# Four MLP edits and 16 of 28 head gathers of the full attentions as transfers from SBUF to SBUF

### Which function is being tuned?

```python
# layer 0
x = x + g * window_attention(ln(x) * (1 + sc) + sh)      # windows of 128 rows, rolled by 64
x = x + g * topk_cross_attention(ln(x) * (1 + sc) + sh)  # 16 of 64 keys
x = x + g * ((silu(a) * b) @ w_m2 + b_m2)                # a, b = h @ w_m1 + b_m1, 1024 each
# layer 1
x = x + cross_attention(...)
# layers 2 and 3, each:
q, k, v = split((ln(x) * (1 + sc) + sh) @ W_qkv + b_qkv)
attn = softmax(einsum('bhqd,bhkd->bhqk', q, k) * scale)   # all 512 keys
x = x + g * (einsum('bhqk,bhkd->bhqd', attn, v) @ W_proj + b_proj)
x = x + cross_attention(ln(x))                            # 64 keys
h = gelu((ln(x) * (1 + sc2) + sh2) @ W_mlp1 + b_mlp1)
x = x + g2 * (h @ W_mlp2 + b_mlp2)
```

### What was edited?

- Of the heads' gathers of the full attentions, those of the upper 8 heads (channel half c = 1), and for lane 1's queries of the first full attention those of all heads, are done by transfers from `q_parts`/`k_parts` in SBUF to `Qs`/`Ks` in SBUF: 8 stacks of 6 transfers (3 copies, 2 sides), on the sync engine's queue. They stand for 16 gathers. The columns of the projection's weights and biases are permuted on the host so that a transfer reads one run of partitions; `Qs` and `Ks` are laid out by lane first. The rows of ones in `Ks` for the moved groups are written by GpSimd.
- MLP inputs: the transposed input goes to two PSUM banks; ScalarE makes the high part (`hH`) as before, and VectorE the full value (`hT`), which was ScalarE's, and then the low part as before. Only the first stage of the up products has to see the high part alone, the others wait for the low part also.
- MLP gates: in the MLPs of layers 2 and 3 the gate is multiplied into the second weights by GpSimd, and no longer by VectorE into the result.
- Each GpSimd piece of the low part of MLP weights is two instructions of half the size.
- The tables of offsets for the scheduler are other ones throughout, and fillers stand elsewhere: 152 in `KEEP_BUSY` and 14 in `WARM_UP`.

```diff
--- before
+++ after
 MR = STACK + 2
+COPIES = {"q": (0, 0, 1), "k": (0, 1, 0)}
...
+GATED_DOWN = ("mlp2", "mlp3")
...
+
+
+def moved_by_dma(u, w, c):
+
+    return c > 0 or (u, w) == (1, "q")
...
                 for t in range(TT):
                     who = ("out", si, u, t)
                     for i in range(DOWN):
                         last = i == DOWN - 1
-                        add(who if last else ("down", si, u, t, i), "out mlp" if last else "down",
+                        add(who if last else ("down", si, u, t, i),
+                            ("out gated" if name in GATED_DOWN else "out mlp") if last else "down",
                             needs=[("up", si, u, m) for m in down_blocks(i) if m % step == 0] +
                             ([("down", si, u, t, i - 1)] if i else []), at_last=[("bias", si, u)] if last else [],
                             takes=[("bank", who, 0)], leaves=[("bank", who, -1)] if last else [])
...
             add(("selectors", si), "selectors", needs=free)
+        add(("ones rows", si), "ones rows", needs=free)
         for u in range(LANES):
             for w in projected(si, u)[:-1]:
+                for c in range(CH):
+                    if moved_by_dma(u, w, c):
+                        add(("stack", si, u, w, c), "stack", needs=[(w, si, u), ("ones rows", si)])
                 for g in range(GROUPS):
+                    if moved_by_dma(u, w, GH * g // HC):
+                        continue
                     who = ("gather", si, u, w, g)
                     add(who, "gather", needs=[(w, si, u), ("selectors", first_full)] + free, takes=[("bank", who, 0)],
                         leaves=[("bank", who, 1)])
...
         for n, (u, g) in enumerate(core_units(s)):
             for m in range(PAIRS * TT):
                 raw, pair = ("raw maxima", si, u, g, m), [("maxima", si, u, g, r, m) for r in range(SIDES)]
-                needs = [("gather", si, v, w, g) for v, w in [(u, "q"), *((v, "k") for v in range(LANES))]] + \
+                needs = [("stack", si, v, w, GH * g // HC) if moved_by_dma(v, w, GH * g // HC) else ("gather", si, v, w, g)
+                         for v, w in [(u, "q"), *((v, "k") for v in range(LANES))]] + \
...
-        Qs = in_arena("Qs", [P, GROUPS, LANES, PAIRS, L], F32R, 0)
-        Ks = in_arena("Ks", [P, GROUPS, PAIRS, SEQ], F32R, 0, lane_bytes)
+        Qs = in_arena("Qs", [P, LANES, GROUPS, PAIRS, L], F32R, 0)
+        Ks = in_arena("Ks", [P, LANES, GROUPS, PAIRS, L], F32R, 0, lane_bytes)
+        stacks = {"q": Qs, "k": Ks}
...
                     for r in range(SIDES):
                         rows_ = slice(r * GH * TT, (r + 1) * GH * TT)
-                        sp.dma_start(Qs[r * SIDE + STACK:r * SIDE + MR, g, u].rearrange("s j q -> s (j q)").bitcast(F32),
+                        sp.dma_start(Qs[r * SIDE + STACK:r * SIDE + MR, u, g].rearrange("s j q -> s (j q)").bitcast(F32),
                                      nmT[rows_, n % 2, :]) \
                             .then_inc(load_max[u][g].sem, load_max[u][g].mark((name, r)))
+                if what == "stack":
+                    u, w, c = k
+                    ld = load_stack[u, w, c]
+                    if w == "k":
+                        sp.wait_ge(pool.sem, pool.at(("ones rows", name)))
+                    else:
+                        sp.wait_ge(vector.sem, vector.all_of(("x", last_mlp(si), v, t) for v in range(LANES)
+                                                             for t in range(TT)))
+                    sp.wait_ge(scalar.sem, scalar.at(("high", name, u, w, c)))
+                    for copy, low in sorted(enumerate(COPIES[w]), key=lambda part: part[1]):
+                        if low:
+                            sp.wait_ge(vector.sem, vector.at(("low", name, u, w, c)))
+                        for r in range(SIDES):
+                            into = stacks[w][r * SIDE + copy * D:r * SIDE + (copy + 1) * D, u]
+                            sp.dma_start(into.rearrange("d g j q -> d (g j q)")
+                                         [:, c * HC // SIDES * L:(c + 1) * HC // SIDES * L].bitcast(F32),
+                                         parts[w][r * SIDE:(r + 1) * SIDE, low, c, u * L:(u + 1) * L]) \
+                                .then_inc(ld.sem, ld.mark((name, copy, r)))
...
+                if what == "gate down":
+
+                    w = place[name]["w2"]
+                    gp.wait_ge(load_v[si].sem, load_v[si].at((name, 0)))
+                    gp.wait_ge(scalar.sem, scalar.at(("gate", s["gate"])))
+                    gp.tensor_tensor(w, w, gates[:, GATES.index(s["gate"]), :].unsqueeze(1).broadcast_to([P, MC, C]),
+                                     ALU.mult).then_inc(pool.sem, pool.mark(("down gated", name)))
...
-                    src = ident[:, :].rearrange("p (h d) -> p h d", d=D)
+                    src = ident[:, :].rearrange("p (r d n) -> p n r d", r=SIDES, d=D)
                     for which, copies in picks.items():
                         for j in copies:
-                            gp.tensor_scalar(pick[:, pick_of[which], :, j, :], src, 0.0, None, ALU.add) \
+                            gp.tensor_scalar(pick[:, pick_of[which], :, j, :].rearrange("p (n r) d -> p n r d", r=SIDES),
+                                             src, 0.0, None, ALU.add) \
+                if what == "ones rows":
+
+                    gp.wait_ge(vector.sem, vector.all_of(("x", last_mlp(si), u, t) for u in range(LANES)
+                                                           for t in range(TT)))
+                    gp.memset(Ks[:, :, GROUPS // CH:].bitcast(F32), 1.0) \
+                        .then_inc(pool.sem, pool.mark(("ones rows", name)))
...
-                    gp.tensor_tensor(wL[:, a_:b_], wM[:, a_:b_], wH[:, a_:b_].bitcast(F32), ALU.subtract) \
+                    mid = (a_ + b_) // 2
+                    gp.tensor_tensor(wL[:, a_:mid], wM[:, a_:mid], wH[:, a_:mid].bitcast(F32), ALU.subtract)
+                    gp.tensor_tensor(wL[:, mid:b_], wM[:, mid:b_], wH[:, mid:b_].bitcast(F32), ALU.subtract) \
                         .then_inc(pool.sem, pool.mark(("weights split", name) if k[0] == len(pieces) - 1 else
                                                       ("weights low", name, a_)))
...
+                    second = cols(bank_of["second", what, si, u, z], CH) if kind in MLP else None
                     act.wait_ge(tensor.sem, tensor.at(("turned", name, u, z)))
                     if s["ln"][1] is not None:
                         made_by, event = mod_event(max(s["ln"][1:]))
                         act.wait_ge(made_by.sem, made_by.at(event))
                     if kind in MLP:
-                        for c in range(CH):
-                            modulate(hH[:, u, c, ts], src[:, c, ts], s["ln"], c, ("h high", name, u, z, c))
+                        modulate(hH[:, u, 0, ts], src[:, 0, ts], s["ln"], 0, ("h high", name, u, z, 0))
+                        modulate(hH[:, u, 1, ts], second[:, 0, ts], s["ln"], 1, ("h high", name, u, z, 1))
+                        continue
                     for c in range(CH):
                         modulate(hT[:, u, c, ts], src[:, c, ts], s["ln"], c, ("h", name, u, z, c))
...
                     if a_ == 16 * C:
+                        if name in GATED_DOWN:
+                            act.wait_ge(pool.sem, pool.at(("down gated", name)))
                         act.wait_ge(load_v[si].sem, load_v[si].at((name, 0)))
                         if not last_core_values(si):
...
-                if s["gate"] is not None and s["kind"] in MLP:
+                if s["gate"] is not None and s["kind"] in MLP and name not in GATED_DOWN:
                     tmp = ht[:, u, t]
                     dve.tensor_tensor(tmp, out_, gates[:, GATES.index(s["gate"]), :], ALU.mult) \
                         .then_inc(vector.sem, vector.mark(("branch", name, u, t)))
...
-                if what == "turn in":
+                if what == "low":
                     u, z = k
                     ts = slice(z * L // cuts(s), (z + 1) * L // cuts(s))
-                    dve.wait_ge(scalar.sem, scalar.at(("h", name, u, z, CH - 1)))
+                    src = cols(bank_of["turn in", si, u, z], CH)
+                    second = cols(bank_of["second", "turn in", si, u, z], CH)
+                    made_by, event = mod_event(max(s["ln"][1:]))
+                    dve.wait_ge(made_by.sem, made_by.at(event))
+                    dve.wait_ge(tensor.sem, tensor.at(("turned", name, u, z)))
+                    for c, pad in enumerate((src, second)):
+                        dve.wait_ge(scalar.sem, scalar.at(("h high", name, u, z, c)))
+                        dve.tensor_scalar(hT[:, u, c, ts], pad[:, 0, ts], modulation(s["ln"][1], c),
+                                          modulation(s["ln"][2], c), ALU.mult, ALU.add) \
+                            .then_inc(vector.sem, vector.mark(("h", name, u, z, c)))
```

(97 more changed lines are left out.)

447 lines of the change are left out of this document (241 added, 206 removed), and 528 rows, old and new, of tables (AHEAD, AHEAD_ALONE, KEEP_BUSY).

### What does the profiler show before the change?

One profiled execution on the slowest core, in us unless ns is written; L12 is line 12 of the kernel. 1 busy time (PEld: TensorE's weight loads), 2 busy tenths in 40 slices (PEclk: granted clock), 3 DMA queues, 4 the chain that ended last, 5 costly groups with the idle time before them and its releaser, 6 DMA issues. The chain is left out here.

```text
span 399.5 us, 8889 instructions; the slowest of 8 cores (394.3 to 399.5 us)
## 1 busy us (share of the span) xinstructions
PE 364.8 (91%) x3129; PEld 286.5 (72%) x3129; DVE 271.0 (68%) x929; ACT 241.5 (60%) x526; POOL 138.5 (35%) x186
## 2 busy tenths in 40 slices
PE   7998979887899998898999999998999999988886
PEld 6985766665799997787764555676899865457676
DVE  2255649999967988644799994647786499334364
ACT  1399993475483345495547888645651667934460
POOL 3603575799734304676000002024403162011030
PEclk9699998899999999999999999999999999999999
DMA  7997850400002102304000000040300600000000
GB/s 179 250 239 267 250 212 3 134 3 0 2 0 83 52 2 82 143 1 130 4 3 2 4 2 2 2 133 3 117 16 2 224 2 1 4 2 0 2 2 26
DMA packets 8879, 25.83 MB, mean 65 GB/s; under 512 B 930, under 2 KB 4484, under 8 KB 7556
## 3 DMA queue, kind: packets, MB, share of 16 engines
q1 hardware_dynamic: 8836, 25.27, 20.6%
HBM read 24.90 MB, written 0.26 MB: 63 GB/s over the span
## 5 line engine op out<-in xcount | busy, mean ns | idle before, releaser
L1512 POOL TENSOR_SCALAR rstd<-mv 128x1 f32<-128x1 f32 x36 | 8.5, 236 | 165.9 <-DVE mv L1843 164.5
L1999 DVE TENSOR_REDUCE nm<-pad 128x1 f32<-128x512 f32 x96 | 59.3, 682 | 3.9 <-PE pad L2348 3.7
L1745 ACT ACTIVATE pr<-pad 128x512 f32<-128x512 f32 x96 | 51.0, 596 | 12.4 <-PE pad L2370 12.1
L1575 POOL TENSOR_TENSOR wL<-wM,wH 128x1024 fp32r<-128x1024 f32 x14 | 33.4, 2386 | 25.5 <-ACT wH L1723 25.4
L2039 PE MATMUL pad<-ident 128*128 128x128 f32 x238 | 37.7, 303 | 4.0 <-POOL ident L1447 1.7
L2096 PE MATMUL pad<-hT,wA 128*128 128x256 f32 (+1 forms) x152 | 35.8, 383 | 2.6 <-ACT hT L1590 1.2
L2039 PEld LDWEIGHTS pad<-ident 128*128 128x128 f32 x238 | 33.3, 212 | 6.5 <-ACT O L1688 1.9
L2096 PEld LDWEIGHTS pad<-hT,wA 128*128 128x128 f32 x152 | 27.6, 197 | 8.1 <-ACT hT L1590 2.0
L2166 PE MATMUL pad<-ident,pr 128*128 128x128 f32 x176 | 25.7, 278 | 6.5 <-ACT pr L1671 2.9
L1945 DVE TENSOR_REDUCE mx<-pad 128x8 f32<-128x512 f32 (+1 forms) x36 | 23.5, 681 | 11.6 <-PE pad L2155 9.8
L1677 ACT ACTIVATE pT<-pad 128x512 f32<-128x512 f32 x44 | 25.3, 630 | 9.5 <-PE pad L2166 9.4
(11 more groups left out here) (155 smaller groups left out, 897.2 us busy)
## 6 DMA issues: line engine op xcount, KB each, us to landing
mod_late<-in_modulations SPq DMA_DIRECT2D x4, 1024.0 KB, 16.1
wM<-in_L_xcond_w_m SPq DMA_DIRECT2D x1, 2048.0 KB, 16.7
wM<-in_L_xcond_W_mlp SPq DMA_DIRECT2D x2, 1024.0 KB, 8.0
wM<-in_L_xcond_fc_w SPq DMA_DIRECT2D x2, 1024.0 KB, 8.2
mod_early<-in_modulations SPq DMA_DIRECT2D x1, 1792.0 KB, 16.0
wM<-in_L_xcond_w_m SPq DMA_DIRECT2D x1, 1024.0 KB, 18.9
wA<-in_L_xcond_w_qkv SPq DMA_DIRECT2D x1, 768.0 KB, 8.4
wA<-in_L_xcond_W_qkv SPq DMA_DIRECT2D x1, 768.0 KB, 5.3
```

Of the source, the lines that this page charges most:

```text
L1575: gp.tensor_tensor(wL[:, a_:b_], wM[:, a_:b_], wH[:, a_:b_].bitcast(F32), ALU.subtract) \
L1745: act.activation(pr[:, pr_slot[who], :], whole(bank_of[who]), ACT.Exp, scale=SCALE) \
L1999: dve.tensor_reduce(nm[:, n % 2, r, m:m + 1], whole(bank_of[what, si, u, g, r, m]), AX.X, ALU.max, negate=True).then_inc(vector.sem, vecto ...
```

### What were the times without the change?

| | |
|---|---|
| time, median of 3 runs | 403.51 us (403.0 to 405.26) |
| the profiled execution: time, span of its slowest core | 401.63 us, 399.5 us |
| spans of the 8 cores | 394.3 to 399.5 us |
| granted TensorE clock, mean of a core | 0.981 to 1.000 |
| busy on the slowest core: TensorE, VectorE, ScalarE, GpSimd | 364.8, 271.0, 241.5, 138.5 us |
| filler matmuls of the tables `KEEP_BUSY` and `WARM_UP` | 114 and 11 |

### What happened to the run time?

The edit cost 3.9% of the run time.

The changed kernel takes 419.67 us, median of 4 runs (418.7 to 421.31), against 404.38 us for the kernel before (4 runs, 403.0 to 405.85). The ratio is 1.0394 with a 95% interval of 1.0336 to 1.0453: the change makes the kernel 4% slower.

What follows compares the result with a forecast made beforehand. The prediction took TensorE to set the pace nearly everywhere, with VectorE as full in the full attentions. It summed 403.5 - 5 (gathers) - 1.5 (end) - 2 (earlier MLPs) + 1 (transfer waits) = 396.0 us, range 389.5 to 402.0.

Steps and rivals of the forecast that it cites:

- some 2 us at the starts of the earlier MLPs: Starts of the MLPs before the last: the same edit as at the end gains some 2 us.
- inputs come from two engines that overlap: Last MLP: high and full input versions come from two overlapping engines, not ScalarE alone; part of 1.5 us gained.
- the 3.5 that the prediction booked for the MLPs: MLPs: 1.5 us gained at the end of the last one and some 2 us at the starts of earlier ones.
- I count half of the 10.5 us as gained: Full attentions: 16 of 28 gathers leave TensorE, 10.5 us of its work; half, 5 us, counted as gained.
- New waits for transfers, 1 us: Full attentions: waits for the transfers take back about 1 us, as mostly only heads used later are moved.
- The end of the last MLP: Last MLP: overlapping input engines and no gate multiplications of 0.43 and 0.42 us gain 1.5 us.
- The 1.37 us from which the prediction started: Last MLP: length of the VectorE chain that follows the making of the high and full inputs.
- The strongest other way: Full attentions: 48 transfers land late, TensorE stops 3 us per lane, clock falls, 407 us; chance of slower 0.10.

### Why was the prediction wrong?

**Main cause.** The prediction said 396.0 us and faster; the kernel takes 419.67 and is slower. The largest cause that one edit shows is a pause: the change let the first up stage of each MLP lane start before the low part of its input was made, though the last third of that stage reads it. TensorE works in order, so it stood inside the stage, 1.74 us in one case, with ready work of the other lane behind it. Idle time ahead of the matmuls that read the low part rose from 1.2 to 6.8 us, and the five first up stages grew from 9.9 to 17.0 us. With those matmuls fed from the high part, nothing else changed, the five took 8.2 us, the kernel went from 416.75 to 409.57 us on the same chip, its least disturbed core from 403.8 to 395.0 us, and a fall of the clock near 280 us that all eight cores had was gone from all. The second part of the loss lies in the two full attentions: on that least disturbed core they took 7.2 us more than in the kernel before (394.3 us in all), 5.8 also without the pause. The other stages together gained from the change once the pause was out.

**The first failed step: "some 2 us at the starts of the earlier MLPs" and "inputs come from two engines that overlap".** The prediction booked a gain just where the pause is. It read the chain at the end, where the input is needed at once, and carried it over "by the same edit" to the MLPs in the middle. There the gap between input and matmuls had been filled with attention work; the change removed that filling with one condition in the list of needs. The two engines also overlap less than was booked: the diff has VectorE wait for ScalarE's high part of each half of the channels before it makes the full value. On one timeline the high part took 274.74 to 275.75 and the full value began at 276.58. Without the pause the stretches that end with an MLP did gain at full clock: 27.84 us against 29.20 in layer 0, 45.30 against 46.79 in layer 2 (with the cross attention before it), 15.62 against 17.29 in layer 3, together 4.5 us (each is the time between the last additions into x of two stages, on cores at clock 1.000). The first cross attention, in which the first MLP starts, lost 1.2 us. Of the net 3.3 us, 1.7 are only the wait for the low part, which that kernel leaves out; so about 1.6 us are left of the 3.5 that the prediction booked for the MLPs.

**The second failed step: "I count half of the 10.5 us as gained".** The gathers, 16 of 28, fell from 18.3 to 7.8 us, so the size was right; none of it was gained. In the kernel before, the first 18 reductions of the first full attention stand in a row with 0.18 us of idle VectorE in 12.72 us: VectorE sets the pace there. From the first maxima pass to the first shifted scores the kernel before took 11.41 us in the first full attention and 11.07 in the second; the changed one took 13.43 (with 3.4 us of half clock in it) and 12.52, with 34 and 46 filler matmuls between, where there were 18 and 6. Without the pause, and at full clock, the second full attention took 51.8 us against 49.3, and the first 81.6 against 78.3. With the order of work kept and only the gathers turned into transfers, the second attention took 30.84 us from its first maxima pass to its last shifted scores, for 30.88 before, though TensorE was busy 2.4 us less in it. The prediction had both halves of this in its hands, that VectorE sets the pace and that fillers take the gathers' place, and they give zero.

**A term put at nothing: the row of ones.** GpSimd now writes ones for the moved groups, 1.8 us, between the statistics of two tiles. In the kernel with only the gathers turned into transfers TensorE stood 1.81 us behind it in the second full attention, and the clock fell there to half for 3.4 us. In the changed kernel without the pause the same write (303.83 us, 1.80 us) stands in the same place: the transposing matmuls behind it begin 4.2 us after the last addition into x, where it was 3.1 before, and the first maxima pass 12.2 us after it, where it was 10.6. How much of the 2.5 us lost in this attention is its doing was not separated.

**"New waits for transfers, 1 us": of the right order, as far as it can be seen.** In the changed kernel the 30 issues of the first attention keep the queue for 19.4 us (182.17 to 201.58); the maxima transfer that was ready at 200.23 was issued at 201.62, 1.4 us late. With the transfers alone it was issued 3.5 us late, and the first full attention took 1.9 us more, with 6.8 us of half clock in it; the two can't be told apart there.

**The end of the last MLP, "1.5 us": mis-sized.** From the first high part to the first matmul on the low part 3.42 us became 3.25, and from the last down matmuls to the last addition into x 1.74 became 1.19: 0.7 us. The chain that ended last shows why the first half is small; of the changed kernel on core 5 (start us, us, what):

```profile
404.05 0.73 DVE hT L1942 x2
...
404.81 0.75 DVE hL L1946
...
405.60 5.46 PE pad L2334 x44
```

VectorE now has 0.73 + 0.75 us at this point of the chain: ScalarE's work left it and VectorE's came in. The 1.37 us from which the prediction started was one subtraction for half of the rows, which ran beside a GpSimd operation (382.64 to 383.91 us); the one for the other half took 0.44.

**The strongest other way, "transfers land late, TensorE stops 3 us per lane, clock falls, 407 us":** the clock did fall and the direction was right, but by another wait. In the changed kernel the transfers land 2.6 to 3.0 us after issue (medians) and no stop of TensorE for them is seen; the clock's part is the larger distance between cores, 15.3 us between fastest and slowest where it was 5.2. It was given a chance of 0.10, because the fall was tied to that one cause instead of to any new pause of TensorE. The Trainium skill, "TensorE: Matmul & The Clock Gate", section "HAM oscillation — how this bites in real kernels", tells of a kernel whose TensorE waits between groups of matmuls and whose clock is cut for it. The traces here agree: the fall at 278.6 us came with the 1.74-us stand and was gone with it, and the stands of 1.8 us behind the row of ones had falls with them at 155.1 and 315.5 us, where the kernel before had none. Not every stand has one: that of 1.62 us in the other lane of the first MLP had none on any core.

**What stays open.** Without the pause the kernel still took 409.57 us, not 404. On its cores at full clock the two full attentions took 5.8 us more than before (81.6 + 51.8 for 78.3 + 49.3), and the first cross attention 1.2. How the 5.8 us divide between the row of ones, the transfers, the fillers in the maxima phase (46 in place of 6 in the second attention) and the new order was not separated. On some cores the second full attention fell to half clock twice for 10.2 us (60.4 us against 51.8). What starts such a fall on one core and not on its neighbour is not shown. The kernel with the low part ahead of the first up stage, in an order made for that, was not tried, so how fast a right kernel without the pause would be is not known.

### What carries over to other kernels?

A stage's list of needs must name what its last instruction reads, not its first: on an engine that works in order, a stage let in early is a pause inside, and ready work behind it is locked out. Before a wait is loosened, look at what filled it; and when an operation stood in a gap made by another engine, taking it away yields an emptier gap, so book it as zero, and price what the new way of doing it adds on the other engines. A change that gains at the end of a program, where nothing else is to be done, says nothing about the same edit in the middle.

### What did the runs show of the hardware that was not expected?

**A small VectorE operation waits out a large GpSimd one.** Timeline of core 5 of the changed kernel, second full attention:

```profile
345.75 1.28 POOL L1644 TENSOR_TENSOR wL<-wM,wH 128x512 fp32r<-128x512 f32 x1 [7.57 <-ACT wH L1797]
345.79 1.28 DVE L2092 CAST nm_parts<-nm 128x8 fp32r<-128x8 f32 x1
...
346.99 1.26 POOL L1645 TENSOR_TENSOR wL<-wM,wH 128x512 fp32r<-128x512 f32 x1
347.10 1.18 DVE L2095 TENSOR_TENSOR nm_parts<-nm,nm_parts 128x8 fp32r<-128x8 f32 x1
...
348.42 0.32 PE L2455 MATMUL pad<-ident,nm_parts 128*16 128x128 f32 x1 [2.11 <-DVE nm_parts L2095]
```

The same two operations take 0.17 us each on core 7, at 347.19 and 347.39 us, where no GpSimd operation ran beside them. TensorE stood 2.11 us for them on core 5, and the long half clock of that core (from 348.5 us) begins right there; that one caused the other was not tested. The Trainium skill, "SBUF — State Buffer", section "SBUF: two separate sides", says that VectorE and GpSimd share a port pair which whoever starts first holds for the whole instruction, GpSimd against a VectorE operation in a two-port mode or with two inputs in SBUF. The trace agrees for these two: VectorE's 0.17-us operations end within 0.05 us of GpSimd's. It goes for a memset too: on core 7, beside 1.81 us of GpSimd's memset from 155.28 on, two normalisations of VectorE took 2.37 us, which take 0.40 us each elsewhere. The kernel before has this as well (1.86 us for one at 151.37).

**A full TensorE doesn't bring the clock back at once.** In 360 to 370 us core 5 was busy 10.00 of 10 us and granted 0.50 throughout. In the kernel without the pause, two falls of 10.2 us on one core went with 8.6 us more in the second full attention (60.4 against 51.8), more than any term of this change was booked for.

**Transfers of 64 KB from SBUF to SBUF cost their queue 0.65 us each** (30 in 19.4 us), so a queue that also carries a wait in the chain (the maxima) should not have 30 of them ahead.
